# 64-row exponent products in the last attention, and one key map with per-bank waits in the neighbourhood attention

## What was changed

In the last attention, each of the two exponent products of a step takes the 64 rows of its own head from the tiles of keys and queries, where it took all 128 rows. In the neighbourhood attention, the keys are projected once for the whole map, in 8 bands of 512 positions (8 lines of the map), into a tile that stays; the score products read their window of 15 x 22 from it. Before, every tile projected its own 330 keys. A band is projected after every fourth tile, and two ahead of the first. Two products that share banks with the scores wait for fewer of the next tile's scores to be read: the turned inverse for those of heads 0 and 1, the output projection for heads 0 to 2, where both waited for all four. GpSimd's gathering waits for the queries and values in place of the keys.

```diff
--- before.py
+++ after.py
@@ -691,9 +691,9 @@
                 if e >= E_RING:
                     pe.wait_ge(weighted, e - E_RING + 1)
                 for u in range(2):
-
-                    mm = pe.matmul(exp_ps[:, e % E_RING, u, q0:CH], kk[p % 2][u][:, j * P:(j + 1) * P],
-                                   q[p % 2][:, s * CH + q0:(s + 1) * CH], start=True, stop=True)
+                    rows = slice(u * HB, (u + 1) * HB)
+                    mm = pe.matmul(exp_ps[:, e % E_RING, u, q0:CH], kk[p % 2][u][rows, j * P:(j + 1) * P],
+                                   q[p % 2][rows, s * CH + q0:(s + 1) * CH], start=True, stop=True)
                 if j >= SB * s:
                     d0 = (j - SB * s) * P
                     for u in range(2):
@@ -1944,7 +1944,7 @@
         m = Memory(nc, c)
         table = m.sb(f"{tag}_table", [P, NKIND, NH0, KEYS])
         keys_in, q_in = m.sb(f"{tag}_keys_in", [P, RING, KEYS]), m.sb(f"{tag}_q_in", [P, RING, P])
-        kt, qt = m.sb(f"{tag}_kt", [P, RING, KEYS]), m.sb(f"{tag}_qt", [P, RING, P])
+        kmap, qt = m.sb(f"{tag}_kmap", [P, T]), m.sb(f"{tag}_qt", [P, RING, P])
         vt = m.sb(f"{tag}_vt", [KC, VT_RING, NKC, NH0, D0])
         neg = m.sb(f"{tag}_neg", [P, NH0, KEYS])
         low = m.sb(f"{tag}_low", [P, NH0])
@@ -1976,6 +1976,16 @@
         def grid(t):
             return t % NTILE // (HW // TC), t % (HW // TC)
 
+        BANDS = HW // TR
+
+        def bands_read(t):
+
+            return min(grid(t)[0] + 2, BANDS)
+
+        def band_after(t):
+
+            return t // (HW // TC) + 2 if t % (HW // TC) == 1 and t // (HW // TC) + 2 < BANDS else None
+
         def raw_of(kind, h):
             r0, c0 = corner[kind][1:]
             return raw[:, h, r0:r0 + WR, c0:c0 + WC]
@@ -1987,7 +1997,7 @@
         def _(pool):
             def take(t):
                 gr, gc = grid(t)
-                need(pool, k_ready, t + 1 - RING)
+                need(pool, qv_ready, t + 1 - RING)
                 pool.tensor_copy(cells(keys_in[:, t % RING, :]), view(src, t, ROW0[gr], WR, COL0[gc], WC))
                 pool.tensor_copy(q_in[:, t % RING, :].rearrange("p (r c) -> p r c", r=TR)[:, :, ::-1],
                                  view(src, t, gr * TR, TR, gc * TC, TC)).then_inc(taken, 1)
@@ -2027,11 +2037,14 @@
                     mm = pe.matmul(qv_ps[0:KC, (n + 1) * P:(n + 2) * P], keys[:, n * KC:(n + 1) * KC], w[:, 2 * P:3 * P],
                                    start=False, stop=True, skip_group_check=True)
                 mm.then_inc(qv_ready, 1)
-                need(pe, k_copied, t)
-                pe.matmul(k_ps[:, 0:KEYS], w[:, P:2 * P], keys, start=True, stop=True, skip_group_check=True).then_inc(k_ready, 1)
+
+            def project_band(i):
+                need(pe, k_copied, i)
+                pe.matmul(k_ps[:, :], w[:, P:2 * P], src[:, i * CH:(i + 1) * CH], start=True, stop=True).then_inc(k_ready, 1)
 
             def score(t):
-                pe.wait_ge(k_copied, t + 1)
+                gr, gc = grid(t)
+                pe.wait_ge(k_copied, bands_read(t))
                 pe.wait_ge(qv_copied, t + 1)
                 need(pe, s_read, t * NH0)
                 need(pe, shift_made, 1 if t == 0 else 0)
@@ -2039,7 +2052,8 @@
                 need(pe, y_copied, t - 3)
                 for h in range(NH0):
                     rows = slice(h * D0, (h + 1) * D0)
-                    pe.matmul(s_ps[:, h, 0:KEYS], qt[rows, t % RING, :], kt[rows, t % RING, :], start=True, stop=True)\
+                    window = kmap[rows, :].rearrange("p (r c) -> p r c", r=HW)[:, ROW0[gr]:ROW0[gr] + WR, COL0[gc]:COL0[gc] + WC]
+                    pe.matmul(cells(s_ps[:, h, 0:KEYS]), qt[rows, t % RING, :], window, start=True, stop=True)\
                       .then_inc(s_ready, 1)
 
             def turn(t, h):
@@ -2054,7 +2068,7 @@
             def turn_inverse(t):
                 pe.wait_ge(widened, t + 1)
                 need(pe, spread_copied, t)
-                need(pe, s_read, min(t + 3, NT) * NH0)
+                need(pe, s_read, min((t + 2) * NH0 + 2, NT * NH0))
                 pe.matmul(s_ps[:, 1, 384:CH], wide[:, t % RING, :, :].rearrange("p h d -> p (h d)"), k["ident"][:, :],
                           start=True, stop=True, skip_group_check=True).then_inc(spread, 1)
 
@@ -2072,14 +2086,16 @@
 
             def finish(t):
                 pe.wait_ge(mean_made, t + 1)
-                need(pe, s_read, min(t + 4, NT) * NH0)
+                need(pe, s_read, min((t + 3) * NH0 + 3, NT * NH0))
                 need(pe, y_copied, t)
                 pe.matmul(s_ps[:, 2, 384:CH], w[:, 3 * P:4 * P], mean_t[:, t % RING, :], start=True, stop=True,
                           skip_group_check=True).then_inc(y_ready, 1)
 
             pe.matmul(s_ps[:, 3, 0:1], w[:, 3 * P:4 * P], bias[:, 2:3], start=True, stop=True, skip_group_check=True)\
               .then_inc(shift_ready, 1)
+            project_band(0)
             project(0)
+            project_band(1)
             for t in range(NT + 3):
                 if t < NT:
                     score(t)
@@ -2088,6 +2104,8 @@
                     turn(t - 1, 1)
                 if t + 1 < NT:
                     project(t + 1)
+                if band_after(t) is not None:
+                    project_band(band_after(t))
                 if 3 <= t:
                     finish(t - 3)
                 if 2 <= t < NT + 2:
@@ -2099,9 +2117,9 @@
 
         @block.scalar
         def _(act):
-            def keys(t):
-                act.wait_ge(k_ready, t + 1)
-                act.activation(kt[:, t % RING, :], k_ps[:, 0:KEYS], ACT.Identity, bias=bias[:, 1:2]).then_inc(k_copied, 1)
+            def keys(i):
+                act.wait_ge(k_ready, i + 1)
+                act.activation(kmap[:, i * CH:(i + 1) * CH], k_ps[:, :], ACT.Identity, bias=bias[:, 1:2]).then_inc(k_copied, 1)
 
             def weights(t, h):
                 g = t * NH0 + h
@@ -2123,6 +2141,7 @@
                                ACT.Identity, bias=shift[:, :]).then_inc(y_copied, 1)
 
             keys(0)
+            keys(1)
             act.wait_ge(shift_made, 1)
             for t in range(NT + 3):
                 if t < NT:
@@ -2132,8 +2151,8 @@
                 if t < NT:
                     weights(t, 1)
                     weights(t, 2)
-                if t + 1 < NT:
-                    keys(t + 1)
+                if band_after(t) is not None:
+                    keys(band_after(t))
                 if 3 <= t:
                     result(t - 3)
                 if t < NT:
```

## What the kernel has to compute

```python
# layer 0: neighbourhood attention, 4 heads of 32, window 7 x 7, two layers one after the other
qkv = (x @ w_qkv.T + b_qkv).reshape(B, H, W, 3, h, d)
attn = jnp.einsum('bijhd,bijpqhd->bijhpq', q, win(kk)) + bias
attn = jax.nn.softmax(attn.reshape(B, H, W, h, k * k), axis=-1)
out = jnp.einsum('bijhpq,bijpqhd->bijhd', attn, win(v)).reshape(B, H, W, C)
y = out @ w_p.T + b_p
...
# layer 3: causal attention over 4096 positions, 8 heads of 16
q, k, v = jnp.split(x @ w_attn, 3, axis=-1)
att = jnp.einsum('bqhd,bkhd->bhqk', q, k) / jnp.sqrt(16)
att = jax.nn.softmax(jnp.where(causal, att, -jnp.inf), axis=-1)
out = jnp.einsum('bhqk,bkhd->bqhd', att, v).reshape(Bt, Tt, Ct) @ w_proj
```

## The kernel as it stood

| what | value |
|---|---|
| time, median of 3 runs | 2913.5 us (2912.53 to 2914.36) |
| profiled execution: its own time / span of its slowest core | 2911.42 us / 2909.8 us |
| spans of the 8 cores | 2893.2 to 2909.8 us |
| TensorE busy | 2536.5 us, 87% of the span |
| VectorE busy | 2096.3 us, 72% |
| ScalarE busy | 1490.7 us, 51% |
| GpSimd busy | 885.3 us, 30% |

### Profiler output for the unedited kernel

One profiled execution on the slowest core, in us unless ns is written; L12 is line 12 of the kernel. 1 busy time (PEld: TensorE's weight loads), 2 busy tenths in 40 slices (PEclk: granted clock), 3 DMA queues, 4 the chain that ended last, 5 costly groups with the idle time before them and its releaser, 6 DMA issues. The chain is left out here.

```text
span 2909.8 us, 39264 instructions; the slowest of 8 cores (2893.2 to 2909.8 us)
## 1 busy us (share of the span) xinstructions
PE 2536.5 (87%) x13409; PEld 1371.2 (47%) x13409; DVE 2096.3 (72%) x3734; ACT 1490.7 (51%) x2659; POOL 885.3 (30%) x707
## 2 busy tenths in 40 slices
PE   5989957777777688999988699999999999987798
PEld 3767722233333236677656344344444444432566
DVE  6667765999999975666556568778878877656443
ACT  4878834444545442344520235556656666644564
POOL 2123224555656632455654320000000000012442
PEclk9999977999998998999989769999999999998899
DMA  3000001111111100000000420001001000014652
GB/s 103 2 2 2 2 23 44 58 58 59 62 70 59 58 0 1 1 1 1 1 8 1 90 97 27 5 5 51 4 7 50 6 5 4 22 57 140 188 148 66
DMA packets 55577, 115.43 MB, mean 40 GB/s; under 512 B 10364, under 2 KB 38372, under 8 KB 49700
## 3 DMA queue, kind: packets, MB, share of 16 engines
q1 hardware_dynamic: 54660, 102.24, 11.8%
q0 software_dynamic: 720, 10.68, 1.0%
HBM read 86.49 MB, written 23.00 MB: 38 GB/s over the span
## 5 line engine op out<-in xcount | busy, mean ns | idle before, releaser
L829 DVE TENSOR_REDUCE l3s_part_max<-l3s_max_ps 128x1 f32<-128x512 f32 (+3 forms) x1152 | 685.2, 641 | 240.6 <-PE l3s_max_ps L723 144.0
L813 ACT ACTIVATE l3s_weights<-l3s_exp_ps 128x1024 f32<-128x1024 f32 (+1 forms) x576 | 518.7, 952 | 434.9 <-PE l3s_exp_ps L695 285.4
L2553 POOL TENSOR_TENSOR ss_drive<-ss_dx,ss_b_row 128x1024 f32<-128x1024 f32 x128 | 310.6, 2428 | 211.3 <-DVE ss_h L2603 211.2
L2508 ACT ACTIVATE ss_decay<-ss_delta,mb_a 128x512 f32<-128x512 f32 x256 | 176.9, 692 | 273.0 <-DVE ss_h L2603 272.9
L2603 DVE TENSOR_TENSOR_SCAN ss_h<-ss_decay,ss_state,ss_drive 128x512 f32<-128x512 f32 x256 | 315.6, 1267 | 0.0
L746 PE MATMUL l3s_out_ps<-l3s_weights,l_v_all 128*32 128x512 f32 (+3 forms) x2304 | 297.4, 578 | 0.0
L2444 PE MATMUL ss_y_ps<-ss_hc,ident 128*128 128x512 f32 x512 | 275.8, 666 | 14.0 <-DVE ss_y L2618 13.9
L601 POOL TENSOR_TENSOR l_part<-l_q,l_k 128x512 f32<-128x512 f32 x8 | 10.2, 1272 | 902.4 <-DMA l_k<-l_ctx 902.4
L1063 POOL TENSOR_TENSOR l2s_low<-l2s_full,l2s_high 128x512 fp32r<-128x512 f32 (+2 forms) x144 | 171.8, 1196 | 185.2 <-ACT l2s_high L1036 168.7
L723 PE MATMUL l3s_max_ps<-l_k,l_q 48*128 48x512 f32 (+3 forms) x576 | 170.4, 509 | 31.8 <-DMA l_k<-l_part 21.5
L1035 ACT ACTIVATE l2s_full<-l2s_exp_ps 128x512 f32<-128x512 f32 (+2 forms) x144 | 81.0, 562 | 195.0 <-PE l2s_exp_ps L982 144.1
(11 more groups left out here) (379 smaller groups left out, 4834.2 us busy)
## 6 DMA issues: line engine op xcount, KB each, us to landing
ss_b_row<-ss_rows_dram SPq DMA_DIRECT2D x32, 1024.0 KB, 5.7
stu_toep_raw<-stu_spectra SPq DMA_DIRECT2D x128, 136.0 KB, 3.1
l_qk<-l_part POOLq DMA_DIRECT2D x4, 2048.0 KB, 15.2
stu_u_freq<-ot_u_hat SPq DMA_DIRECT2D x32, 256.0 KB, 4.1
lf_u<-stu_u_freq SPq DMA_DIRECT2D x32, 256.0 KB, 3.5
l_ctx<-l3s_out SPq DMA_DIRECT2D x128, 34.0 KB
l_part<-l_qk SPq DMA_DIRECT2D x32, 128.0 KB
na_raw<-L_raw SPq DMA_DIRECT2D x2, 1232.0 KB
```

Source lines behind the costliest of these rows:

```text
L813: act.activation(weights[:, e % PW_RING, :, q0:CH], exp_ps[:, e % E_RING, :, q0:CH], ACT.Exp, scale=scale)\
L829: dve.tensor_reduce(part_max[:, u, t, ck:ck + 1], max_ps[:, g % M_RING, 0:width], AX, ALU.max).then_inc(reduced, 1)
L2508: act.activation(decay[:, s % A_RING, :], delta[:, g // NST % 2, half, :], ACT.Exp, scale=a[:, half, g % NST:g % NST + 1])\
L2553: pool.tensor_tensor(drive[:, g % U_RING, :, :], dx[:, c % 2, :, :], row, ALU.mult).then_inc(S["driven"], 1)
```

## On the chip

The edit saved 2.2% of the run time.

The changed kernel takes 2850.9 us (median of 5 runs, 2843.2 to 2924.7), the kernel before 2912.5 us (5 runs, 2907.4 to 2914.4). The ratio is 0.9781, with a 95% interval of 0.9763 to 0.9799.

The account below looks back on a forecast made before the run. The prediction took TensorE to set the pace in the last attention. From 2913.5 us it took 50 for that attention and 11 for the neighbourhood attention: about 2852 us, 2815 to 2886 in 8 cases of 10.

Parts of the forecast that it names:

- TensorE sets the pace in the last attention before the change: Last attention: TensorE works almost without a gap, 2.83 us per batch of two steps; VectorE needs 2.48 us for its reductions.
- Four 64-row products take 0.86 us: Last attention, exponent products: two pairs of 64 rows take 0.86 us in place of 1.13, 0.27 less for a batch.
- The batch falls to 2.56 us: Last attention: batch falls to 2.56 us, hardly above VectorE's 2.48; of about 70 us saved, mutual waits leave 50 us.
- The neighbourhood attention gives 11 us: Neighbourhood attention: key projections of 36 us give way to bands of 14 us; of TensorE's 22 us, 11 count.
- The band costs: Neighbourhood attention, key projection: 16 bands of 512 columns at 0.87 us each cost 14 us.
- The relaxed waits: Neighbourhood attention: they keep the earlier output projection from waiting for a tile's last score; no size given.
- The way to the other side: Last attention: 64-row products don't overlap, 0.43 us each; a step costs 0.86 us, not 0.57; about 3050 us; slower: 0.04.

## Review

### Why the prediction came out

The time forecast was 2852 us with a range of 2815 to 2886, and 2850.9 was measured. The main cause of the gain is the 64-row form of the exponent products in the last attention. It takes 0.75 us off TensorE's work on a full batch: four products take 0.47 us in place of 1.13, and the pair of maximum products ahead of them 0.33 in place of 0.42. The stage is 55 us shorter (968.3 to 912.8 us in the median of the cores), and with those products alone the kernel took 2861 us. What stops the gain in a full batch, at 2.70 us, is the ring of three banks between TensorE and VectorE. That the two halves of TensorE's array work on the products at the same time is the reason for the 0.47 us, but not for the 2.70: with both products put into the same half the batch was 2.70 us too.

- *TensorE sets the pace in the last attention before the change.* Right. With reductions of 256 in place of 512 columns the kernel before kept its full batch of 2.98 us.
- *Four 64-row products take 0.86 us, by the pair of 48-row maximum products beside them, which hold the engine for 0.43 us.* Wrong; this is the term that was mis-sized. They take 0.47 us. The 0.43 us that was read held more than the products: the same maximum pair holds TensorE for 0.42 to 0.43 us ahead of 128-row products and for only 0.33 to 0.34 ahead of 64-row ones (2199.39 to 2199.73 in the changed kernel), and for 64-row products back to back it is 0.235 a pair. The 1.13 us held more too: 128-row products take 0.23 us next to each other, and the first and the last of four 0.1 us more. The saving on TensorE is 0.75 us a batch (0.66 in the exponent products, 0.09 in the pair ahead of them), not 0.27. The Trainium skill, "TensorEngine Tiling (Array Packing)", section "Theoretical Speedup", gives up to twice the speed for a dimension of 64 or less; this case's rows agree: with both products forced into one half four of them took 0.93 us, in two halves 0.47.
- *The batch falls to 2.56 us, hardly above VectorE's 2.48, and some of the gain goes to mutual waits; 50 us.* The sum came out near the 53 to 55 us measured, by luck, two errors that cancel: TensorE saved more than twice as much, and more of it was lost. The full batch was 2.98 us and not 2.83, because the batch that was read had a half-width weighting in it, and it ended at 2.70 us and not 2.56. Of the 0.75 us that TensorE saved, 0.28 arrived. The other 0.47 is a wait of the fourth maximum product for the first reduction to free its bank. That the ring holds it is shown from both sides: with shorter reductions the changed kernel's batch fell to 2.44 us and its attention by another 95 us (the kernel before lost 27 by the same edit); with exponent products that took 0.46 us longer, both in one half of the array, the batch stayed at 2.70. More banks for the maxima were not tried. The Trainium skill, "TensorEngine Tiling (Array Packing)", section "PSUM Bottleneck", says that tiling speeds up TensorE and not the emptying of its banks; the trace agrees, the reduction of a bank still takes 0.62 us. The gain of 53 to 55 us holds a loss as well: at full clock 267 of the 288 batches alone became 64 us shorter, but the cores spent more of the stage at half the clock, as the last section shows.
- *The neighbourhood attention gives 11 us.* Right in size: its end came 12.8 us earlier. The band costs were right (0.87 us forecast, 0.86 measured). The relaxed waits were mentioned, with the right reason, but had no term of their own, and most of the gain hangs on them: with the old waits put back into the changed kernel 10.3 of the 12.8 us went. The relaxed waits without the key map were not run; in the kernel before TensorE shows no idle time ahead of the output projection in 60 of a core's 64 tiles. Taking the key projection from between the values and the output projection lets TensorE arrive before VectorE has read the fourth score; without the relaxed waits it stands there in nearly every ordinary tile (4.93 us a tile in place of 4.64, in the median).
- *The way to the other side, two 64-row products that don't overlap at 0.43 us each.* It didn't happen, and it was priced too high. With both products in the same half, where they can't overlap, they take 0.23 us each, as 128-row products do next to each other, and less than the 0.28 that four of those take in the mean beside 48-row products. At full clock that kernel's batches were still shorter than before, 785 us in place of 822 for the 267 compared.

One part of the time had no term in the forecast: the median span of the four cores of a die fell by 67 us on one die and by 79 on the other (2895.9 to 2829.2, 2904.9 to 2825.7), the slowest core's by only 60.5. The slowest core ran about the first 116 us of its attention at half the clock, some 70 us longer than a fast core of the same execution. The change makes that stretch longer, as the last section shows; why stays open.

### What to carry over

When one engine's work is cut, price the new pace as the loop through the buffers that it shares with the next engine, step by step, and not as the larger of two sums of busy time: here the loop had one reduction, one product, the weighting and a product's latency in it. Take the price of a changed product from back-to-back rows of the nearest form, and look at what follows it, since a row's pitch also holds the change to the next form. Read a test at the batch as well as at the product: taking the overlap away doubled the time of the products and left the full batch as it was. And when work is removed from between a producer and a waiting consumer, look again at how much each wait asks for: a wait that was hidden behind the removed work may take the gain back.

### What the runs showed of the hardware

The granted clock falls to 0.50 (1.2 GHz, the lower of TensorE's two levels) ahead of the last attention, in a stretch in which transfers fill the DMA engines and TensorE has pauses: on the slowest core of the changed kernel TensorE is busy for 9.15 us of the 20 from 1620 to 1640. The cores of one execution then come back to 1.00 at different times. Stretches of the changed kernel, on its slowest core and on a fast one (busy us and count of each engine, then the granted clock, the DMA share and GB/s):

```profile
core 3: us, PE busy (x) PEld busy (x) DVE busy (x) ACT busy (x) POOL busy (x), PEclk, DMA share, GB/s
1680.00:1740.00 60.00, 58.22 (x243) 22.58 (x235) 36.00 (x65) 22.76 (x27) 14.45 (x5) 0.50 0.11 32
...
core 5: us, PE busy (x) PEld busy (x) DVE busy (x) ACT busy (x) POOL busy (x), PEclk, DMA share, GB/s
1680.00:1740.00 60.00, 54.28 (x346) 22.63 (x344) 52.52 (x96) 32.28 (x39) 3.88 (x2) 1.00 0.15 46
```

Core 3 did 243 matmuls in these 60 us and core 5 did 346; core 3's attention took 925.7 us and core 5's 906.8. So some 8 to 19 us of the slowest core's attention go with when its clock rises: two cores of the kernel before had a long stretch too (978.5 and 978.6 us against 966 to 970 on the others). TensorE was busy nearly throughout on both cores of the rows above (58.22 and 54.28 us of 60), so its busy time in this stretch doesn't tell them apart.

The 64-row products go with more time at half the clock. Within the attention the granted clock stood at 0.50 for 58 to 91 us on the cores of the kernel before (median 63) and for 84 to 144 us on those of the changed kernel (median 104). It was 94 to 162 us with the 64-row products alone and 82 to 166 with the old waits back, but 58 to 86 us with the neighbourhood part alone. With the 64-row products and reductions of 256 columns, where TensorE waits less for VectorE, it was 60 to 80 us again. What in the changed kernel keeps the clock down isn't shown.
